# A mixture-of-experts kernel whose first tile table is made from five routing rounds instead of six

## The chip, the cores and the metric

The kernel runs on one core of a Trainium2 chip, in one launch. Its time is device microseconds of an execution; the median over several runs is compared. TensorE multiplies, VectorE, ScalarE and GpSimd compute, SyncE issues most transfers; GpSimd issues the indirect ones (rows scattered to places that a list gives).

## What is computed

32 sequences of 128 tokens with 128 features go through cross attention and then a feed-forward layer of 8 experts, of which each token uses two. The matrices, cut to what matters:

```python
x = x + xattn(layernorm(x), ctx, masks, Wq, Wkv, Wc)     # 16 heads of 8
xf = layernorm(x).reshape(4096, 128)
logits = xf @ router_w.T                                 # 8 experts
top_vals, top_idx = top_k(logits, 2); probs = softmax(top_vals)
for e in range(8):
    w = sum(where(top_idx == e, probs, 0), axis=-1)
    h = gelu(xf @ w1[e].T + b1[e])                       # 512 wide
    out += w * (h @ w2[e].T + b2[e])
x = x + out
```

## The kernel before

**Attention, in slots.** Slots `s = 0..36` (`LAST_SLOT` = 36) run one sequence each, as a pipeline: slot `s` takes the maxima of sequence `s`, the exponentials of `s - 3`, the weighted values of `s - 4` and the projection and residual of `s - 5`. Each engine has its own program of these slots; semaphores join them.

**Routing, in rounds.** Four sequences make a round, eight rounds in all. VectorE finds the two best experts of every token (`top_of` to `pick`), their ranks (`row_ranks`, from a small product on TensorE, `rank`), the row numbers and the gate shares (`row_indices`, `share_sum`, `share_first`, `share_second`), each step in a slot of its own (`routing(s, lag)`). GpSimd scales (`row_scale`, `scale_gap`, `share_ratio`), and scatters the normalised rows to a buffer in HBM, `dispatch_d`, sorted by expert: eight indirect transfers of 128 rows a round (`send_row`, L708), through `send_next`, spread over the slots by `SENDS`. The last round, 7, ends behind the attention: `route_last` (19 VectorE instructions) runs before the first tile, and its scatters go out between tiles, one after tiles 8, 11, ... 29 (`LAST_SENDS_AT`, every third).

**Experts, in tiles.** 71 tiles of 128 rows each: SyncE loads a tile's weights (`load_w1`, L529, six ahead) and its rows (`load_tile`, L523), TensorE turns the rows (`turn_tile`, L1236), multiplies (`up`, L1245), VectorE adds the bias (`add_bias`, L1784), ScalarE takes the GELU, TensorE multiplies again (`down`, L1254), VectorE adds (`sum_y`, L1791), ScalarE gates, and GpSimd scatters the result to `result_d` (`store_tile`: `wait_taker`, L793, and the indirect transfer, L794). Every engine does tile after tile, with `between(t)` behind tile `t` for what is left of the routing.

**Two tables.** Which expert and which row a tile starts at is worked out on VectorE, on one partition, in chained small instructions (`link`: each waits for the one before). `table_first` makes it for the first `FIRST` = 40 tiles from the counts of six rounds (20 links, three parts, in slots 33 to 35; L1531 to L1555). Only full tiles are taken from six rounds, so `FIRST` is 48 - 8. `table_second` makes the other 31 (`REST`) when round 7 is counted (30 links in ten parts behind tiles 6 to 15). SyncE waits for the first table (L534), loads the expert and row numbers of eight tiles into registers (`table_values`, L409, at every eighth tile; TensorE and VectorE do so for the expert numbers), issues two weight loads, and waits for the scatters of rounds 3 to 5 (`rows_gone`, L378) before the first row load. Before tile 40 it waits for the second table, for the scatters of rounds 5 to 7 and for padding rows, which `store_pad` writes behind tiles 24 to 31.

**The end.** When the first 55 tiles are stored, the results of the first six rounds are loaded and added between tiles; those of the last two follow behind tile 70.

Of the kernel before, what the change touches and what calls it, by code (L numbers as in the profile page):

```python
# [16 lines left out]
P = 128  # L17
# [28 lines left out]
SENDS_LAST = {0: 3, 1: 3, 2: 2}  # L46
# [6 lines left out]
FIRST_ROUNDS = 6  # L53
FIRST_BATCHES = FIRST_ROUNDS * GB
FIRST = FIRST_BATCHES * SEQ * TOPK // P - EXPERTS
REST = TILES - FIRST
OLD_TILES = FIRST + EXPERTS + 7
FIRST_GROUPS = FIRST_BATCHES // GB
# [5 lines left out]
PADS_AT = 24  # L64
LAST_SENDS_AT = 8
# [12 lines left out]
TABLE_STEPS = FIRST_STEPS + 30  # L78
# [14 lines left out]
def xattn_ffn(nc, x, ctx_t, mask, mask_t, wq_t, wkv_t, wc_t, router_t, w1_t, b1, w2_t, b2, out):  # L93
    stack = ExitStack()
    with stack:
# [78 lines left out]
        tile_no_i = sb("tile_no_i", [1, FIRST], I32)  # L174
# [18 lines left out]
        def carve(region):  # L193
            at = [0]

            def take(words):
# [9 lines left out]
        lone = carve(take(2 * TOKENS // P + FIRST + 2 * TILES + 8 * EXPERTS + 2 * EXPERTS * (TOKENS // P) + 12 * EXPERTS + 1  # L206
                          + 2 * max(FIRST * EXPERTS, REST * 2 * EXPERTS) + 2 * FIRST)[0:1])
        tile_lim, tile_no = lone(2 * TOKENS // P), lone(FIRST)
        expert_of, start_of = (lone(TILES).bitcast(I32) for _ in range(2))
# [8 lines left out]
        expert_f, start_f = lone(FIRST), lone(FIRST)  # L218
# [14 lines left out]
        first_total_ps, total_ps = feed[:, GT - EXPERTS:GT], tail[:, GT - EXPERTS:GT]  # L233
        rank_ps = [(tail if r == ROUND - 1 else feed)[:, 0:GB * EXPERTS] for r in range(ROUND)]
# [183 lines left out]
        def _(sp):  # L418
# [120 lines left out]
            sp.wait_ge(sexp_done, UNITS * FIRST_BATCHES)  # L539
# [42 lines left out]
        def _(pool):  # L582
# [69 lines left out]
            def constants():  # L652
# [4 lines left out]
                nc.gpsimd.iota(tile_no_i[:], [[1, FIRST]], base=0, channel_multiplier=0).then_inc(iotas_made, 1)  # L657
# [69 lines left out]
            for s in range(LAST_SLOT + 1):  # L727
# [27 lines left out]
                if r is not None:  # L755
                    scale_gap(r)
                    if r >= FIRST_ROUNDS:
                        share_ratio(r)
                n = 0
                for lag, count in SENDS.items():  # L760
                    r = routing(s, 3 + lag)
                    if r is not None and r < FIRST_ROUNDS - 1:
# [5 lines left out]
                if s - LAST_SLOT + len(SENDS_LAST) > 0:  # L768
                    for _ in range(SENDS_LAST[s - LAST_SLOT + len(SENDS_LAST) - 1]):
                        send_next(FIRST_ROUNDS - 1)  # L770
# [35 lines left out]
        def _(act):  # L806
# [119 lines left out]
            for s in range(LAST_SLOT + 1):  # L926
# [45 lines left out]
                if r is not None and r < FIRST_ROUNDS:  # L972
# [50 lines left out]
        def _(pe):  # L1023
# [139 lines left out]
            for s in range(LAST_SLOT + 1):  # L1163
# [19 lines left out]
                if r is not None:  # L1183
# [5 lines left out]
                    elif r == FIRST_ROUNDS - 1:  # L1189
                        pe.wait_ge(v_copied, GROUPS)  # L1190
# [68 lines left out]
            def between(t):  # L1259

                if t == 1:
                    rank(ROUND - 1)
                if t == 4:
                    pe.wait_ge(carried, ROUND)
                    routed(pe, ROUND - 1, RANKS_STEP)
                    nc.tensor.matmul(total_ps, ones_b[:], carry[:, ROUND, :], start=True, stop=True).then_inc(total_done, 1)
# [21 lines left out]
        def _(dve):  # L1288
# [240 lines left out]
            def table_first(part):  # L1529
# [16 lines left out]
                if part == 2:  # L1546
                    link(nc.vector.tensor_scalar(steps_at[:, 0:EXPERTS], whole, -float(P), float(REGION), ALU.mult, ALU.add))
                    link(nc.vector.tensor_tensor(first(passed), spread(tile_no, EXPERTS), by_tile(ends[1][:, 0:EXPERTS], FIRST), ALU.is_ge))
                    link(nc.vector.tensor_reduce(expert_f, first(passed), AX.X, ALU.add))
                    link(nc.vector.tensor_copy(expert_of[:, 0:FIRST], expert_f))  # L1550
                    link(nc.vector.tensor_tensor(first(passed2), first(passed), by_tile(steps_at[:, 0:EXPERTS], FIRST), ALU.mult))
                    link(nc.vector.tensor_reduce(start_f, first(passed2), AX.X, ALU.add))
                    link(nc.vector.scalar_tensor_tensor(out=start_of[:, 0:FIRST], in0=tile_no, scalar=float(P), in1=start_f,
# [3 lines left out]
            for s in range(LAST_SLOT + 1):  # L1557
# [14 lines left out]
                late = r is not None and r < FIRST_ROUNDS - 1  # L1572
# [79 lines left out]
                if r is not None and r >= FIRST_ROUNDS - 1:  # L1652
# [4 lines left out]
                if s == LAST_SLOT - 4:  # L1657
                    dve.wait_ge(sexp_done, UNITS * FIRST_BATCHES)
# [15 lines left out]
            def route_last(r):  # L1674
                row_stats2(BATCH - 1)
                top_of(r, 0)
                row_moments2(BATCH - 1)
                mark_equal(r, 0)
                row_var2(r)
                mark_number(r, 0)  # L1680
                first_number(r, 0)
                choose(r, 0)
                mask_first(r)
                top_of(r, 1)
                mark_equal(r, 1)
                mark_number(r, 1)
                first_number(r, 1)
                choose(r, 1)
                pick(r)
                top_gap(r)  # L1690
                sum_round(r)
                carry_on(r)

            def between(t):

                r = ROUND - 1
                if t == 1:
                    norm_rows(r)
                if t == 2:
# [150 lines left out]
```

## Time and profile before

| what | value |
|---|---|
| median of 3 runs | 381.74 us (380.43 to 382.9) |
| the profiled execution | 384.18 us, its span 382.4 us |
| TensorE busy | 313.0 us, 82% of the span |
| VectorE, ScalarE, GpSimd busy | 253.7, 232.8, 233.5 us |
| mean granted TensorE clock | 0.921 of 2.4 GHz |
| chain that ended last | PE 41%, POOL 22%, issue 15%, DVE 8%, SP's queue 6% |

The span is the time from the first to the last instruction of one profiled execution. Busy time says what an engine did, not what the kernel waited for; that is read from the order of the instructions around a gap. In the profile PE is TensorE's matrix products, PEld its weight loads, DVE VectorE, ACT ScalarE, POOL GpSimd, SP SyncE; SPq is SyncE's transfer queue. L708 is line 708 of the kernel.

### The profile page before, as it was taken

What the parts mean: (1) busy time and instruction counts of PE and PEld (TensorE: products, weight loads), DVE (VectorE), ACT (ScalarE), POOL (GpSimd) and SP (SyncE); (2) the same over time, 40 slices, a digit from 0 to 9 for tenths busy, and PEclk for the clock granted to TensorE, in tenths of its full rate; (3) what the DMA queues carried; (4) which work ended last, traced back from release to release, by engine and by line L of the source; (5) the groups of instructions that cost most, each with busy time, mean ns of one, the idle gap of its engine ahead of it and who ended that gap; (6) DMA issues with size and microseconds to landing.
All of it is one profiled execution on the core that took longest, in us unless ns stands there. A gap on an engine that the chain in (4) does not pass through costs nothing.

```text
span 382.4 us, 11565 instructions
## 1 busy us (share of the span) xinstructions
PE 313.0 (82%) x3720; PEld 254.6 (67%) x3720; DVE 253.7 (66%) x755; ACT 232.8 (61%) x566; POOL 233.5 (61%) x385
## 2 busy tenths in 40 slices
PE   1738689798997979797988089899999999999940
PEld 1214367566666657575766079889999999998930
DVE  5736278868888889788868826685455555556752
ACT  1332278569787888878788046556666666666520
POOL 6643146442487786858486786577877666665550
PEclk9966579889999999999999669999999999999985
DMA  7669963547474453532030385564976767659946
GB/s 188 120 189 177 248 160 107 139 54 189 117 194 133 144 168 101 159 103 76 19 83 30 99 261 184 173 209 155 281 234 210 222 189 222 209 172 344 289 120 192
DMA packets 62282, 63.74 MB, mean 167 GB/s; under 512 B 14157, under 2 KB 46308, under 8 KB 62064
## 3 DMA queue, kind: packets, MB, share of 16 engines
q1 hardware_dynamic: 55168, 50.59, 48.0%
q0 software_dynamic: 4320, 8.47, 6.4%
q10 hardware_dynamic: 2736, 3.94, 3.3%
q8 instruction: 32, 0.52, 0.6%
q14 instruction: 26, 0.21, 0.2%
HBM read 37.65 MB, written 11.88 MB: 130 GB/s over the span
## 4 chain that ended last, share of the span: by engine, by line
PE 41%; POOL 22%; issue 15%; DVE 8%; SPq 6%; DMA 4%; ACT 2%; DVEq 0%; POOLq 0%; ACTq 0%
PE sexp L1254 15%; PE smax L1245 14%; POOL dispatch_d L708 12%; SPq L450 5%; PE smax L1050 3%; DVE shift L1325 2%; PE tail L1094 2%; POOL rstd L668 2%; DMA mask_cols<-mask_t_dram 1%; POOL qpart L625 1%; DMA stacks<-result_d 1%; POOL shift L632 1%; POOL xq L620 1%; DVE probs L1784 1%; DVE stats L1297 1%
## 5 line engine op out<-in xcount | busy, mean ns | idle before, releaser
L1325 DVE TENSOR_REDUCE shift<-smax 128x4 f32<-128x512 f32 x128 | 86.8, 683 | 39.3 <-PE smax L1050 38.3
L794 POOL DMA_INDIRECT result_d<-y_out,stacks x71 | 70.7, 995 | 31.5 <-issue 29.7
L708 POOL DMA_INDIRECT dispatch_d<-rows_out,row_i x64 | 63.6, 993 | 34.2 <-DVE rows_out L1454 16.8
L879 ACT ACTIVATE probs<-sexp 128x512 f32<-128x512 f32 x128 | 74.2, 592 | 14.4 <-PE sexp L1058 13.5
L1254 PE MATMUL sexp<-w_sb,probs 128*128 x568 | 76.4, 278 | 3.3 <-ACT probs L992 3.1
L1245 PE MATMUL smax<-probs,w_ring 128*128 128x128 f32 x568 | 77.7, 281 | 1.7 <-ACT probs L988 1.0
L1784 DVE TENSOR_TENSOR probs<-smax,b_cols 128x512 f32<-128x512 f32 x71 | 49.1, 691 | 42.2 <-PE smax L1245 38.8
L1254 PEld LDWEIGHTS sexp<-w_sb,probs 128*128 128x128 f32 x568 | 69.2, 192 | 6.0 <-issue 5.9
L1245 PEld LDWEIGHTS smax<-probs,w_ring 128*128 128x128 f32 x568 | 70.7, 196 | 3.3 <-issue 2.6
L992 ACT ACTIVATE probs<-probs 128x512 f32<-128x512 f32 x71 | 44.8, 631 | 38.4 <-DVE probs L1784 37.9
L1050 PE MATMUL smax<-stacks 64*128 64x128 bf16 x512 | 49.7, 231 | 12.2 <-DMA stacks<-shift_t 4.9
L1050 PEld LDWEIGHTS smax<-stacks 64*128 64x128 bf16 x512 | 30.4, 99 | 36.1 <-DVE shift L1325 15.8
L1058 PE MATMUL sexp<-stacks 64*128 64x128 bf16 x512 | 47.6, 226 | 0.0
L1094 PE MATMUL tail<-probs,values 128*32 128x128 f32 x1024 | 36.3, 285 | 0.3 <-ACT probs L879 0.3
L1791 DVE TENSOR_TENSOR probs<-sexp,b_sb 128x128 f32<-128x128 f32 x71 | 20.6, 290 | 21.4 <-PE sexp L1254 21.4
L997 ACT ACTIVATE y_out<-probs,stacks 128x128 f32<-128x128 f32 x71 | 28.3, 399 | 4.1 <-DVE probs L1791 4.0
L1058 PEld LDWEIGHTS sexp<-stacks 64*128 64x128 bf16 x512 | 29.1, 97 | 0.9 <-issue 0.2
L1094 PEld LDWEIGHTS tail<-probs,values 128*32 128x32 f32 x1024 | 27.1, 113 | 3.7 <-ACT probs L879 0.5
L632 POOL TENSOR_TENSOR shift<-shift 128x16 f32<-128x16 f32 x32 | 7.0, 219 | 35.8 <-DVE shift L1325 35.4
L793 POOL TENSOR_TENSOR wait_taker<-zero 128x1 f32<-128x1 f32 x71 | 14.2, 200 | 14.3 <-ACT y_out L997 13.8
L988 ACT ACTIVATE probs<-prep 128x128 f32<-128x128 f32 x36 | 9.9, 274 | 16.3 <-PE prep L1236 15.8
L1236 PE MATMUL prep<-ident_wide,stacks 128*128 128x128 f32 x36 | 10.1, 282 | 8.9 <-DMA stacks<-dispatch_d 8.9
(213 smaller groups left out, 504.0 us busy)
## 6 DMA issues: line engine op xcount, KB each, us to landing
w_ring<-w_t_dram SPq DMA_DIRECT2D x71, 256.0 KB, 3.6
stacks<-kpart SPq DMA_DIRECT2D x48, 128.0 KB
stacks<-qpart SPq DMA_DIRECT2D x48, 128.0 KB
stacks<-dispatch_d SPq DMA_DIRECT2D x71, 65.0 KB, 3.2
stacks<-result_d ACTq DMA_DIRECT2D x12, 256.0 KB, 4.5
w_sb<-w_t_dram SPq DMA_DIRECT2D x8, 256.0 KB
out_dram<-xw SPq DMA_DIRECT2D x8, 256.0 KB, 3.2
ctx<-ctx_t_dram SPq DMA_DIRECT2D x7, 256.0 KB, 2.9
```

The costliest lines, as they stand in the source:

```text
L708: nc.gpsimd.indirect_dma_start(out=dispatch_d, out_offset=bass.IndirectOffsetOnAxis(ap=row_i[r % RR][:, k, b:b + 1], axis=0), in_=rows_out ...
L794: nc.gpsimd.indirect_dma_start(out=result_d, out_offset=bass.IndirectOffsetOnAxis(ap=xg[r][:, D + 1:D + 2].bitcast(U32), axis=0), in_=y_ou ...
L879: nc.scalar.activation(dst, sexp[hp][:], ACT.Exp).then_inc(exp_done, 1)
L992: nc.scalar.activation(hidden[i], biased[i], ACT.Gelu).then_inc(gelu_done, 1)
L997: nc.scalar.activation(y_out[r][:], y_sum[i], ACT.Copy, scale=xg[r][:, D:D + 1]).then_inc(y_gated, 1)
L1050: return nc.tensor.matmul(smax[hp][:, i, :], qstack[g][rows, 4 * m + i, ks], kstack[g][rows, 4 * m + i, ks], start=True, stop=True)
L1058: return nc.tensor.matmul(sexp[hp][:, i, :], kstack[g][rows, 4 * m + i, ks], qstack[g][rows, 4 * m + i, ks], start=True, stop=True)
L1094: last = nc.tensor.matmul(tail[32 * j:32 * (j + 1), c * SEQ:(c + 1) * SEQ], values[n // GB % 2][:, n % GB, h, :], probs[n % 2][:, h * SEQ: ...
L1245: last = nc.tensor.matmul(up_ps[i][:, c * P:(c + 1) * P], w1_ring[t % WRING][:, c * P:(c + 1) * P], xg_t[i], start=True, stop=True)
L1254: last = nc.tensor.matmul(down_ps[i], hidden[i][:, c * P:(c + 1) * P], w2_sb[:].rearrange("p e c d -> p (e c d)")[:, bass.ds(e * FF + c * ...
L1325: nc.vector.tensor_reduce(shift4[n % 2][:, hp, 0, 4 * m:4 * m + 4], smax[hp][:], AX.X, ALU.max, negate=True).then_inc(max_taken, 1)
L1784: nc.vector.tensor_tensor(biased[i].rearrange("p (c t) -> p c t", c=FC), up_ps[i].rearrange("p (c t) -> p c t", c=FC), bias, ALU.add).then ...
```

## The change

The first table is made from five rounds, so it holds 40 - 8 = 32 tiles; the second holds 39. The steps move accordingly:

- the first count is taken on TensorE in slot 30 instead of 33, and the three parts of the first table run in slots 31 to 33 (`BATCH - 1` to `BATCH + 1`);
- SyncE waits for the scatters of rounds 2 to 4 before the first row load;
- round 5 is routed like the earlier ones: its row numbers and shares come in slot 33, and its eight scatters in slots 33 to 36 (1, 2, 3, 2);
- two of round 6's eight scatters go out before the first tile and six behind tiles 0 to 5; round 7's go out behind tiles 9, 11, ... 23;
- round 7's gap and ratio on GpSimd move behind tile 3, `route_last` is cut in three parts behind tiles 0, 1 and 2, and its later steps move to tiles 3 to 7;
- the second table runs behind tiles 8 to 25 in 18 pieces, with 33 links instead of 30: tiles of the first six rounds must still come before the others, so the count at six rounds is now worked out there;
- the padding rows go behind tiles 16 to 23;
- each row of the table begins at a multiple of eight words.

The diff, cut to its core:

```diff
-SENDS_LAST = {0: 3, 1: 3, 2: 2}
-FIRST_ROUNDS = 6
-FIRST = FIRST_BATCHES * SEQ * TOPK // P - EXPERTS
-OLD_TILES = FIRST + EXPERTS + 7
+FIRST_ROUNDS = 5
+OLD_ROUNDS = 6
+OLD_BATCHES = OLD_ROUNDS * GB
+FIRST = FIRST_ROUNDS * GB * SEQ * TOPK // P - EXPERTS
+MOST = -(-max(FIRST, REST) // 8) * 8
+TABLE = -(-TILES // 8) * 8
+OLD_TILES = OLD_BATCHES * SEQ * TOPK // P + EXPERTS - 1
-PADS_AT = 24
-LAST_SENDS_AT = 8
+PADS_AT = 16
+SENDS_BEFORE = 2
+LAST_SENDS_AT = 9
+TABLE_AT = 8
...
-        expert_of, start_of = (lone(TILES).bitcast(I32) for _ in range(2))
+        expert_of, start_of = (lone(TABLE)[:, 0:TILES].bitcast(I32) for _ in range(2))
...
@@ gpsimd
-            for _ in range(TOPK * GB):
-                send_next(FIRST_ROUNDS)
+            for _ in range(SENDS_BEFORE):
+                send_next(ROUND - 2)
             row_scale(ROUND - 1)
             place_rows(ROUND - 1)
-            scale_gap(ROUND - 1)
-            share_ratio(ROUND - 1)
 
             def between(t):
-                n, off = divmod(t - LAST_SENDS_AT, 3)
+                if t < TOPK * GB - SENDS_BEFORE:
+                    send_next(ROUND - 2)
+                if t == 3:
+                    scale_gap(ROUND - 1)
+                    share_ratio(ROUND - 1)
+                n, off = divmod(t - LAST_SENDS_AT, 2)
                 if off == 0 and 0 <= n < TOPK * GB:
                     send_next(ROUND - 1)
@@ tensor, the slots
                     if r == FIRST_ROUNDS:
                         pe.wait_ge(table_steps, 1)
-                    elif r == FIRST_ROUNDS - 1:
-                        pe.wait_ge(v_copied, GROUPS)
+                    elif r > FIRST_ROUNDS:
+                        routed(pe, r - 1, RANKS_STEP)
                     rank(r)
...
-                if s == ROUTE_AT + GB * FIRST_ROUNDS:
+                if s == ROUTE_AT + GB * FIRST_ROUNDS + 1:
                     pe.wait_ge(carried, FIRST_ROUNDS)
-                    routed(pe, FIRST_ROUNDS - 1, RANKS_STEP)
+                    pe.wait_ge(v_copied, GROUPS)
@@ vector, the slots
-                late = r is not None and r < FIRST_ROUNDS - 1
+                late = r is not None and r < OLD_ROUNDS
...
-                if LAST_SLOT - 3 <= s < LAST_SLOT:
-                    table_first(s - LAST_SLOT + 3)
+                if BATCH - 1 <= s < BATCH + 2:
+                    table_first(s - BATCH + 1)
@@ vector, the tiles
             def between(t):
                 r = ROUND - 1
-                if t == 1:
+                if t < 3:
+                    route_last(r, t)
+                if t == 3:
                     norm_rows(r)
-                if t == 2:
+                if t == 5:
                     row_ranks(r)
                     row_terms(r)
-                if t == 3:
+                if t == 6:
                     row_numbers(r)
                     row_indices(r)
-                if t == 4:
+                if t == 7:
                     share_sum(r)
                     share_first(r)
                     share_second(r)
-                if 6 <= t < 16:
-                    table_second(t - 6)
+                if 0 <= t - TABLE_AT < 18:
+                    table_second(t - TABLE_AT)
...
-            route_last(ROUND - 1)
             dve.wait_ge(bias_loaded, 32)
             experts = table_values(mybir.EngineType.DVE, expert_of, 0, EXPERTS - 1)
```

## Rows read from the trace of the kernel before

**Rows 1.** Stretches: length, busy us of PE, PEld, DVE, ACT, POOL, clock, DMA share, GB/s.

```profile
212.00:214.00 2.00, 0.00 (x0) 0.00 (x0) 1.79 (x8) 0.00 (x0) 1.72 (x3) 0.74 0.12 35
...
226.00:228.00 2.00, 2.00 (x21) 1.92 (x20) 0.98 (x2) 0.94 (x3) 1.74 (x2) 0.85 0.87 279
```

**Rows 2.** Timeline, PE: start, us, engine, line, operation, out<-in, count [idle before, releaser]; transpositions 0, 32.

```profile
220.51 0.45 PE L1236 MATMUL prep<-ident_wide,stacks 128*128 128x128 f32 x1 [8.93 <-DMA stacks<-dispatch_d]
...
288.38 0.27 PE L1236 MATMUL prep<-ident_wide,stacks 128*128 128x128 f32 x1
```

**Rows 3.** Waits of SyncE's queue from 195 us on: total, times, longest.

```profile
SPq L409 <- DVE stacks L1553: 14.1, 1, 14.1
```

**Rows 4.** Timeline, SyncE's queue: the first weight loads and row loads.

```profile
215.65 0.88 SPq L529 DMA_DIRECT2D w_ring<-w_t_dram  x2
218.21 1.20 SPq L523 DMA_DIRECT2D stacks<-dispatch_d  x2
```

**Rows 5.** Timeline, VectorE: slots 32 to 36, then tiles 0, 5 and 8.

```profile
198.60 0.26 DVE L1330 RECIPROCAL denom<-heads 128x16 f32<-128x16 f32 x1 [1.99 <-PE heads L1110]
...
203.34 0.14 DVE L1534 COPY stacks<-feed 1x8 f32<-1x8 f32 x1
...
210.10 0.28 DVE L1547 TENSOR_SCALAR stacks<-stacks 1x8 f32<-1x8 f32 x1
...
212.77 0.19 DVE L1553 SCALAR_TENSOR_TENSOR stacks<-stacks 1x40 int32<-1x40 f32 x1
...
214.92 0.21 DVE L1454 TENSOR_TENSOR rows_out<-rows_out,ratio 128x4 f32<-128x4 f32 x1
...
218.89 0.17 DVE L1412 TENSOR_TENSOR carry<-carry,round_sum 128x8 bf16<-128x8 bf16 x1
223.68 0.69 DVE L1784 TENSOR_TENSOR probs<-smax,b_cols 128x512 f32<-128x512 f32 x1 [4.62 <-PE smax L1245]
...
235.29 0.69 DVE L1784 TENSOR_TENSOR probs<-smax,b_cols 128x512 f32<-128x512 f32 x1
...
242.54 0.69 DVE L1784 TENSOR_TENSOR probs<-smax,b_cols 128x512 f32<-128x512 f32 x1 [1.22 <-issue]
```

**Rows 6.** Timeline, GpSimd, ahead of the tiles and at tiles 0 and 5.

```profile
202.14 1.04 POOL L668 TENSOR_TENSOR rstd<-var_eps,minus_half 128x4 f32<-128x4 f32 x1 [1.43 <-DVE var_eps L1350]
...
204.07 1.05 POOL L708 DMA_INDIRECT dispatch_d<-rows_out,row_i  x1 [0.61 <-issue]
...
228.75 0.22 POOL L691 TENSOR_TENSOR scaled_gap<-gap,rstd 128x4 f32<-128x4 f32 x1
...
230.03 0.19 POOL L793 TENSOR_TENSOR wait_taker<-zero 128x1 f32<-128x1 f32 x1
...
239.07 0.18 POOL L793 TENSOR_TENSOR wait_taker<-zero 128x1 f32<-128x1 f32 x1 [0.20 <-ACT y_out L997]
```

**Rows 7.** Timeline, GpSimd, a dispatch scatter between two tiles, then the next two tiles.

```profile
246.92 0.99 POOL L794 DMA_INDIRECT result_d<-y_out,stacks  x1 [0.52 <-issue]
...
249.19 0.22 POOL L793 TENSOR_TENSOR wait_taker<-zero 128x1 f32<-128x1 f32 x1
...
250.59 0.22 POOL L793 TENSOR_TENSOR wait_taker<-zero 128x1 f32<-128x1 f32 x1
```

**Rows 8.** Stretches of the three first-table parts, VectorE's table instructions alone: their sum.

```profile
sum 6.76, DVE 5.97; mean DVE 1.99
```

**Rows 9.** Timeline, GpSimd: the last dispatch scatter.

```profile
290.67 0.96 POOL L708 DMA_INDIRECT dispatch_d<-rows_out,row_i  x1 [0.30 <-ACT y_out L997]
```

**Rows 10.** Timeline, SyncE's queue: the row load of tile 40.

```profile
297.30 0.33 SPq L523 DMA_DIRECT2D stacks<-dispatch_d  x1
```

**Rows 11.** Part 6 of the page: issues, KB each, median us from issue to landing.

```profile
stacks<-dispatch_d SPq DMA_DIRECT2D x71, 65.0 KB, 3.2
```

**Rows 12.** Timeline, VectorE and GpSimd: the longest dispatch scatter.

```profile
254.05 0.66 DVE L1757 TENSOR_TENSOR stacks<-stacks 1x496 f32<-1x496 f32 x1
254.14 1.41 POOL L708 DMA_INDIRECT dispatch_d<-rows_out,row_i  x1 [0.31 <-issue]
```

More of the change, by code:

```diff
@@ L77 @@
 PADS_STEP = FIRST_STEPS + 2
-TABLE_STEPS = FIRST_STEPS + 30
+TABLE_STEPS = FIRST_STEPS + 33
 def bf16_parts(value):
@@ L233, in xattn_ffn @@
         first_total_ps, total_ps = feed[:, GT - EXPERTS:GT], tail[:, GT - EXPERTS:GT]
+        old_total_ps = tail[:, GT - 2 * EXPERTS:GT - EXPERTS]
         rank_ps = [(tail if r == ROUND - 1 else feed)[:, 0:GB * EXPERTS] for r in range(ROUND)]
@@ L761, in _ @@
                     r = routing(s, 3 + lag)
-                    if r is not None and r < FIRST_ROUNDS - 1:
+                    if r is not None and r < OLD_ROUNDS:
                         for _ in range(count):
@@ L971, in _ @@
                 r = routing(s, 3)
-                if r is not None and r < FIRST_ROUNDS:
+                if r is not None and r < OLD_ROUNDS:
                     share_ratio(r)
@@ L1651, in _ @@
                     row_numbers(r)
-                if r is not None and r >= FIRST_ROUNDS - 1:
+                if r is not None and r >= OLD_ROUNDS:
                     row_indices(r)
@@ L1672, in _, with route_last @@
                         row_moments(4)
[L1674 to L1692, printed above, removed]
+            def route_last(r, part):
+                if part == 0:
+                    row_stats2(BATCH - 1)
+                    top_of(r, 0)
+                    row_moments2(BATCH - 1)
+                    mark_equal(r, 0)
+                    row_var2(r)
+                    mark_number(r, 0)
+                if part == 1:
+                    first_number(r, 0)
+                    choose(r, 0)
+                    mask_first(r)
+                    top_of(r, 1)
+                    mark_equal(r, 1)
+                    mark_number(r, 1)
+                if part == 2:
+                    first_number(r, 1)
+                    choose(r, 1)
+                    pick(r)
+                    top_gap(r)
+                    sum_round(r)
+                    carry_on(r)
             def between(t):
                 r = ROUND - 1
-                if t == 1:
+                if t < 3:
+                    route_last(r, t)
+                if t == 3:
                     norm_rows(r)
-                if t == 2:
+                if t == 5:
                     row_ranks(r)
                     row_terms(r)
-                if t == 3:
+                if t == 6:
                     row_numbers(r)
                     row_indices(r)
-                if t == 4:
+                if t == 7:
                     share_sum(r)
@@ L1728, in table_second @@
                     link(nc.vector.tensor_tensor(count, last_row[0:1, :], first_row[0:1, :], ALU.subtract))
-                if part == 1:
+                if part in (1, 3):
+                    if part == 3:
+                        link(nc.vector.tensor_copy(count, old_total_ps[0:1, :]))
                     link(nc.vector.tensor_tensor(over[:, :, 0, :], spread(count, TOKENS // P),
@@ L1732, in table_second @@
                                                  ALU.is_gt))
+                if part == 2:
                     link(nc.vector.tensor_reduce(ceil_new, over[:, :, 0, :], AX.X, ALU.add))
+                if part == 4:
+                    link(nc.vector.tensor_reduce(floor_ceil[:, :, 0], over[:, :, 0, :], AX.X, ALU.add))
                     link(nc.vector.tensor_tensor(tiles_of[:, 0:EXPERTS], floor_ceil[:, :, 0], done, ALU.subtract))
-                if part == 2:
+                if part == 5:
                     link(nc.vector.tensor_tensor(tiles_of[:, EXPERTS:], ceil_new, floor_ceil[:, :, 0], ALU.subtract))
```

60 lines of the change are left out of this document (29 added, 31 removed).

## The prediction

> **What bounds the kernel now.** I read the stretches of time first, then SyncE's waits, then the orders of TensorE, SyncE, GpSimd and VectorE around the change. The stretches show where TensorE has nothing to do: from 212 us on it is busy 0.00 us, its granted clock is at 0.74 on the way to the lower of its two levels, 1.2 GHz, and only in 226 to 228 us is the mean back at 0.85 [rows 1]. The first transposition of a tile starts at 220.51 us and ends a wait of 8.93 us for a load of dispatched rows [rows 2]. SyncE's waits name the first reason why that load is late, 14.1 us for the table [rows 3], and its queue shows the second: the first two weight loads at 215.65 us, 2.69 us after the table's last instruction ended (212.77 + 0.19), and the first two row loads only at 218.21, after the last scatter of round 5 [rows 4, 5]. So the gap is the table first, the scatter next, and then the load itself. After that TensorE runs on to transposition 32 at 288.38 us [rows 2].
>
> The other thing to see is GpSimd. From its row_scale at 202.14 us to its first tile at 230.03 it has hardly a pause: sixteen scatters and the arithmetic of two rounds [rows 6]. Every tile then asks it for one scatter more. Where it is behind, a tile costs it 1.40 us (249.19 to 250.59), and a dispatch scatter put between two tiles 1.28 us (from 247.91, the end of the scatter before, to 249.19) [rows 7].
>
> **The change, part by part.** *The earlier start.* With 32 tiles from five rounds SyncE needs the scatters of rounds 2 to 4, all issued by the end of slot 32, and the 20 table links stand in slots 31 to 33 instead of 33 to 35. In slot 33, where the first of the three parts began at 203.34 us, the third now runs; its seven links took 2.9 us (210.10 to 212.96), and with half a microsecond more ahead of it the table ends near 206.7 [rows 5]. Add the 2.69 us and 0.88 for two weight loads: the row loads go out near 210.3. By the old distance from load to transposition (218.21 to 220.51) tile 0 is turned near 212.6, some 8 us earlier [rows 2, 4]. The links themselves take 6.76 us with their waits [rows 8]. I cost their move at nothing: slots 34 and 35 are rid of them, and in slot 32 VectorE idles 1.99 us before a normalisation [rows 5]. Uncovered, they cost 6.76 us; that is the far bound.
>
> *VectorE ahead of tile 0.* Round 6's shares ended at 215.13 us (214.92 + 0.21); the 19 instructions of route_last followed to 219.06, and the first add_bias ran at 223.68, waiting for TensorE. Now route_last stands behind add_bias. VectorE still ends round 6's shares at about 215.4 (they wait for a ratio from GpSimd), reads the expert numbers (the 1.22 us of idle time before the add_bias at 242.54 is such a read) and runs add_bias 0 at about 216.6, 7.1 us earlier [rows 5]. Part of that goes back: the 3.9 us of route_last (215.13 to 219.06) now lie between tiles 0, 1 and 2. From add_bias 0 to add_bias 5 I take 12.4 us where it was 11.6 (223.68 to 235.29): some of the old 11.6 were waits at the low clock, and route_last fills them [rows 1, 5]. Add_bias 5 is then at 229.0, 6.3 us earlier. From there to transposition 32 it was 53.1 us (235.29 to 288.38 [rows 2, 5]). The second table is longer by three links but cut so that a piece fits behind sum_y, while the reads of expert numbers at tiles 8, 16 and 24 all fall beside routing or a table piece; I take gain and loss as equal, the read's 1.22 us as the bound to either side. Left alone, transposition 32 would come at 282.1 us.
>
> *GpSimd's sends.* None of GpSimd's work is saved; six of round 6's eight scatters and the gap and ratio of round 7 move behind tile 0. Ahead of it they cost 6 x 1.28 and 1.28 us (228.75 to 230.03), so GpSimd reaches tile 0 at 230.03 - 7.7 - 1.3 = 221.0 us [rows 6, 7]. One term goes the other way: round 5's shares come one slot later, behind the variance for which row_scale waited until 202.14, so the first scatter starts near 203.5 and row_scale follows; the two are done at about 205.9, where it was 205.1 (204.07 + 1.05) [rows 6]. That gives 221.8. This slide isn't in the trace: it lies between nothing and some 3 us (all but a part of the links ahead of it); I take 0.8, since four instructions of about 0.2 us stand between.
>
> From there to the last scatter of round 7, now behind tile 23, GpSimd owes 24 tiles x 1.40 = 33.6, 14 scatters x 1.28 = 17.9, and the gap and ratio, 1.3: 52.8 us, ending at 274.6. It is behind throughout: today it takes tile 5 at 239.07, 3.8 us after that tile's add_bias; after the change it gets there at 221.8 + 5 x 2.68 + 1.3 = 236.5, 7.5 us after add_bias [rows 5, 6].
>
> *The new gate.* SyncE waits for exactly that last scatter before it loads tile 32. The same wait stands before tile 40 today and shows its price: the last scatter ended at 291.63 us (290.67 + 0.96), and the row load went out at 297.30, 5.67 us later, the read of two table rows and a weight load included [rows 9, 10]. Row loads land 3.2 us after issue in the median [rows 11]: 300.5. Today that is hidden: at the mean of 2.1 us a tile (220.51 to 288.38) tile 40 is due near 305 [rows 2]. After the change tile 32 can be turned at 274.6 + 5.67 + 3.2 = 283.5 us, and is wanted at 282.1: a wait of 1.4 us. The sum is 288.38 - 283.5 = 4.9 us won. Behind tile 32 there are no scatters of rows or table pieces any more, and the tail is the same, so the 4.9 us stay to the end.
>
> *The padding* puts both rows of the table on whole groups of eight words. The read of 1.22 us was of the expert row, which began on such a group already; SyncE reads both rows ahead of need except at the gate, whose 5.67 us hold both reads. If the other row became free that were 1.2 us; I take nothing.
>
> *A rule that speaks against the change.* One scatter in the tile phase took 1.41 us instead of 0.96; it started at 254.14, beside a table link of VectorE at 254.05 [rows 9, 12]. The Trainium skill, page SBUF — State Buffer, section SBUF: two separate sides, says that GpSimd cannot write the descriptors of its DMAs while VectorE runs certain two-port operations (an fp32 copy inside SBUF is its example), and gives 620 ns growing to about 3100. By that figure 14 scatters would lose about 35 us, an estimate from that page; the trace agrees with the direction in this one scatter and not with the size.
>
> **The rivals.** (A) *No wait at tile 32.* If GpSimd's line is 1.4 us shorter, the early start is kept whole: 6.3 us. For it: the slide may be nothing, and a row load has landed in 2.3 us. Against: the line has no slack. Time 381.74 - 6.3 = 375.4. (B) *VectorE is late anyway.* The 3.9 us of route_last add in full to the 11.6 of the first tiles, so add_bias 5 comes at 216.6 + 11.6 + 3.9 = 232.1, and the read at tile 24 costs its 1.22 us behind a reduction: transposition 32 at 232.1 + 53.1 + 1.2 = 286.4, behind the gate; 2.0 us won, 379.7. For it: in the first tiles nothing is queued ahead to hide a late add_bias. (C) *Scatters beside VectorE's work are slowed*, by 0.45 us each as in the one case (1.41 - 0.96) [rows 9, 12]. Fourteen make 6.3 us on GpSimd's line; the gate moves to 289.8, 1.4 us later than transposition 32 now: 383.1, slower. It decides from 11 slow ones of the 14 on. Against: most scatters beside links kept their 0.96. (D) *The links are not covered in slots 31 to 33*: 6.76 - 4.9 = 1.9 us slower, 383.6; against it speaks that the same links leave the slots just behind. For an earlier start that isn't had at all, the table or round 4's scatters would have to end after 215; nothing in the rows does that.
>
> **How the numbers follow.** The profiled execution took 384.18 us with a span of 382.4; less 4.9 that is 379.3. The median of the runs, 381.74, lies 2.4 below it, so I predict 376.8 on that scale. My chances: the forecast 0.50 (its own range 375.3 to 378.3, 1.5 us of GpSimd's line to either side), A 0.20, B 0.18, C 0.07, D 0.05. The range 374.2 to 380.2 holds the forecast, most of A and B, and leaves C and D out. About 1%, 3.8 us, is what a measurement of this kernel can tell from no change. Faster by more: four fifths of the forecast, A, a little of B, 0.62. Within it: the rest of both, most of C and D, 0.34. Slower by more: C or D at some 1.4 times its price (8.7 us of loss), 0.04.
>
> **What would show it.** Right: TensorE turns tile 0 near 212.6, add_bias 0 runs near 216.6, GpSimd begins its tiles near 222 and ends round 7 near 275 without a pause, and before tile 32 SyncE waits for scatters and TensorE some 1 to 3 us for the load. A shows as no wait there; B as tile 32 wanted only after 284; C as many scatters over 1.2 us; D as a last attention product after 213. The prediction is wrong if GpSimd's line is paced by something else than itself, or if the start doesn't move.

## The result and the profile after

The changed kernel takes 373.84 us (median of ten runs, 371.07 to 376.78), the kernel before 380.82 us in the ten runs beside it (378.61 to 384.68): 0.9818 of its time, 95% interval 0.9781 to 0.9855, so about 7.0 us less. The forecast was 4.9 us less, and 376.8 us; 373.84 lies 0.4 us under the lower end of its range.

The profiled execution took 378.13 us with a span of 376.4. It is 4 us above the median, and one has to know why before reading it: the attention itself ends some us earlier or later from one execution to the next. All distances that are compared below therefore begin at the last row maximum of the attention (the last reduction of 512 columns on VectorE, in slot 31) and end at the transposition of the last tile. VectorE's and TensorE's timelines have both ends, first in the kernel before:

```profile
194.50 0.68 DVE L1325 TENSOR_REDUCE shift<-smax 128x4 f32<-128x512 f32 x1
...
363.14 0.27 PE L1236 MATMUL prep<-ident_wide,stacks 128*128 128x128 f32 x1
```

That is 168.64 us. The timeline of the changed kernel, with the rows that answer to [rows 2] and [rows 4 to 10], engine by engine:

```profile
195.41 0.68 DVE L1331 TENSOR_REDUCE shift<-smax 128x4 f32<-128x512 f32 x1
...
206.46 0.18 DVE L1559 SCALAR_TENSOR_TENSOR stacks<-stacks 1x32 int32<-1x32 f32 x1
...
214.62 0.17 DVE L1460 TENSOR_TENSOR rows_out<-rows_out,ratio 128x4 f32<-128x4 f32 x1
216.35 0.69 DVE L1799 TENSOR_TENSOR probs<-smax,b_cols 128x512 f32<-128x512 f32 x1 [1.57 <-PE smax L1250]
...
228.33 0.69 DVE L1799 TENSOR_TENSOR probs<-smax,b_cols 128x512 f32<-128x512 f32 x1 [0.81 <-PE smax L1250]
...
234.29 0.17 DVE L1448 TENSOR_SCALAR index<-ratio 128x4 f32<-128x4 f32 x1 [0.86 <-POOL ratio L701]
...
203.87 0.99 POOL L713 DMA_INDIRECT dispatch_d<-rows_out,row_i  x1 [2.23 <-DVE rows_out L1460]
...
221.91 0.18 POOL L798 TENSOR_TENSOR wait_taker<-zero 128x1 f32<-128x1 f32 x1
...
274.33 0.96 POOL L713 DMA_INDIRECT dispatch_d<-rows_out,row_i  x1 [0.30 <-issue]
...
208.17 0.88 SPq L534 DMA_DIRECT2D w_ring<-w_t_dram  x2
209.41 1.20 SPq L528 DMA_DIRECT2D stacks<-dispatch_d  x2
...
269.26 0.33 SPq L528 DMA_DIRECT2D stacks<-dispatch_d  x1
278.27 0.33 SPq L534 DMA_DIRECT2D w_ring<-w_t_dram  x1
278.79 0.64 SPq L528 DMA_DIRECT2D stacks<-dispatch_d  x1
...
213.13 0.30 PE L1241 MATMUL prep<-ident_wide,stacks 128*128 128x128 f32 x1 [0.96 <-DMA stacks<-dispatch_d]
214.15 2.05 PE L1250 MATMUL smax<-probs,w_ring 128*128 128x128 f32 x8 [0.72 <-ACT probs L993]
...
278.29 0.27 PE L1241 MATMUL heads<-ident_wide,stacks 128*128 128x128 f32 x1
...
281.58 0.33 PE L1241 MATMUL prep<-ident_wide,stacks 128*128 128x128 f32 x1 [1.23 <-DMA stacks<-dispatch_d]
...
356.69 0.27 PE L1241 MATMUL prep<-ident_wide,stacks 128*128 128x128 f32 x1
```

From 195.41 to 356.69 it is 161.28 us, 7.4 us less than before and close to the 7.0 of the medians. Tile 0 is turned at 213.13, after a wait of 0.96 us for its rows. The last scatter of round 7 ends at 275.29, SyncE issues the row load of tile 32 at 278.79, TensorE turns the tile at 281.58 after its wait. SyncE's queue and TensorE, in the view of waits (total, times, longest), answer to [rows 3]:

```profile
SPq L383 <- DMA dispatch_d<-rows_out,row_i: 7.1, 1, 7.1
...
SPq L414 <- DVE stacks L1559: 6.9, 1, 6.9
...
PE prep L1241 <- DMA stacks<-dispatch_d: 2.2, 2, 1.2
```

The wait for the first table is halved (14.1 before). TensorE's wait of 8.93 us for the first rows [rows 2] is down to 0.96; its other wait for rows, 1.23 us, is the one at tile 32. SyncE stands 7.1 us before tile 32 for the scatters. What has not got better is the clock. The stretches around the first tile (columns as in [rows 1]):

```profile
212.00:214.00 2.00, 0.47 (x3) 0.14 (x1) 0.00 (x0) 0.56 (x2) 1.90 (x3) 0.98 0.84 261
214.00:216.00 2.00, 1.85 (x9) 1.88 (x9) 0.52 (x3) 0.00 (x0) 1.50 (x3) 0.50 0.96 295
216.00:218.00 2.00, 1.54 (x7) 1.17 (x7) 1.48 (x8) 1.54 (x2) 1.23 (x2) 0.50 0.88 288
```

It still falls to 0.50, 1.2 GHz, just when the first tiles run.

### The profile page after: what moved, and what is told of

The parts are those of the page before. It is cut to its first block, busy times and chain, and to the rows that moved or that the text cites. A ratio compares the mean times of both kernels' runs of the same rounds, so it can differ in the third digit from the quotient of the medians.

```text
span 376.4 us, 11570 instructions
## 1 busy us (share of the span) xinstructions
PE 316.8 (84%) x3721; PEld 257.5 (68%) x3721; DVE 252.6 (67%) x758; ACT 232.5 (62%) x566; POOL 234.1 (62%) x385
## 4 chain that ended last, share of the span: by engine, by line
POOL 29%; PE 29%; issue 19%; DVE 7%; SPq 7%; DMA 6%; ACT 2%; POOLq 0%; ACTq 0%; DVEq 0%
POOL dispatch_d L713 14%; PE sexp L1259 9%; PE smax L1250 8%; SPq L455 5%; POOL result_d L799 4%; DVE shift L1331 3%; PE smax L1055 3%; PE tail L1099 2%; POOL rstd L673 2%; POOL wait_taker L798 2%; DMA mask_cols<-mask_t_dram 1%; DMA stacks<-result_d 1%; POOL qpart L630 1%; POOL shift L637 1%; POOL xq L625 1%
## 5 line engine op out<-in xcount | busy, mean ns | idle before, releaser
L1055 PE MATMUL smax<-stacks 64*128 64x128 bf16 x512 | 50.8, 235 | 9.7 <-DMA stacks<-shift_t 3.2
L1099 PE MATMUL tail<-probs,values 128*32 128x128 f32 x1024 | 37.2, 289 | 0.3 <-ACT probs L884 0.3
L798 POOL TENSOR_TENSOR wait_taker<-zero 128x1 f32<-128x1 f32 x71 | 14.9, 209 | 11.5 <-ACT y_out L1002 10.9
L1789 DVE TENSOR_TENSOR xw<-xw,stacks 128x512 f32<-128x512 f32 x16 | 11.0, 687 | 7.6 <-DMA stacks<-result_d 7.3
```

The lines of the kernel that those rows point to most:

```text
L1055: return nc.tensor.matmul(smax[hp][:, i, :], qstack[g][rows, 4 * m + i, ks], kstack[g][rows, 4 * m + i, ks], start=True, stop=True)
L1099: last = nc.tensor.matmul(tail[32 * j:32 * (j + 1), c * SEQ:(c + 1) * SEQ], values[n // GB % 2][:, n % GB, h, :], probs[n % 2][:, h * SEQ: ...
```

## The experiments

My theory after the result was: GpSimd's line, up to the last scatter of round 7, holds tile 32; and the read of the two table rows, which the padding made cheaper, lies on the path twice. All runs in one table, us from the last row maximum, and the ratio to the kernel before where it was timed:

| kernel | tile 0 turned | add_bias 5 | tile 16 turned | last scatter ends | tile 32 turned | tile 70 turned | ratio (95%) |
|---|---|---|---|---|---|---|---|
| before | 26.0 | 40.8 | 61.3 | 97.1 | 93.9 | 168.6 | 1 |
| changed | 17.7 | 32.9 | 53.1 | 79.9 | 86.2 | 161.3 | 0.982 (0.978 to 0.986) |
| e1, the same | 17.9 | 33.1 | 53.2 | 80.1 | 86.1 | 161.7 | 0.976 (0.970 to 0.982) |
| e2, no padding | 19.2 | 34.2 | 54.4 | 81.2 | 88.6 | 163.3 | 0.986 (0.981 to 0.990) |
| e3, reads ahead of gate | 18.0 | 33.0 | 53.1 | 79.9 | 85.1 | 159.9 | 0.979 (0.974 to 0.983) |
| e4, scatter each tile | 18.1 | 32.5 | 52.6 | 69.9 | 84.3 | 158.9 | 0.970 (0.964 to 0.976) |
| e5, padding alone | 26.8 | 40.8 | 61.4 | 97.2 | 93.9 | 168.6 | 0.999 (0.996 to 1.003) |
| e6, scatters late | 18.2 | 33.0 | 53.2 | 85.4 | 91.7 | 168.6 | |
| e7, route_last whole | 17.5 | 36.0 | 55.8 | 82.6 | 89.2 | 164.0 | |
| e8, table in pairs | 18.5 | 33.3 | 54.3 | 80.0 | 87.4 | 162.0 | |
| e9, four words | 17.7 | 32.0 | 52.6 | 79.5 | 85.5 | 161.0 | |
| e10, rows before weights | 17.1 | 31.8 | 52.6 | 69.7 | 84.5 | 159.1 | 0.976 (0.971 to 0.981) |
| e11, kept busy | 19.6 | 32.6 | 52.7 | 69.7 | 84.5 | 159.2 | 0.977 (0.972 to 0.982) |
| e12, ratio sooner | 17.1 | 31.0 | 50.2 | 69.2 | 82.1 | 157.2 | 0.970 (0.965 to 0.974) |

Three profiles of what turned out to be equal kernels (changed, e1, e9) span 161.0 to 161.7; differences under 0.7 us in that column are not read. Each distance is of one profile. The ratios can't rank the kernels with the new order: the same kernel came out at 0.982 and at 0.976.

**e1: the yardstick.** No edit.

> The changed kernel as it is, the yardstick for the runs beside it: 373.8 us by every theory. Its profile should again show the last scatter of round 7 end near 275 us, SyncE's row load of tile 32 some 3.5 us later and TensorE waiting 1 to 1.5 us for tile 32.

The distances came again: last scatter to row load 3.3 us, TensorE's wait at tile 32 was 0.68 us, with a further 0.45 at tile 33.

**e2: is the padding worth nothing?**

```diff
-TABLE = -(-TILES // 8) * 8
+TABLE = TILES
```

> The changed kernel with the table rows not padded: the second row begins at word 7 of a group of eight again. Theory P (padding makes the read of the second row cheaper, by some 1.1 us a read): SyncE's pair of reads takes 2.5 us in place of 1.4 us, the first row loads go out 2.7 us after the table's last link instead of 1.5, the row load of tile 32 comes 4.6 us after the last scatter instead of 3.5, and the end is 1.1 us later: 374.9. Theory Q (padding is worth nothing; the 5.67 us that the kernel before needed from the last scatter to the row load of tile 40 held SyncE's own queue, which issued the row load of tile 39 only at 293.23): distances of 1.5 and 3.5 us as in the changed kernel, 373.8.

Theory P. The timeline of e2 (VectorE's last table link, SyncE's first loads, the last scatter, SyncE at tile 32, TensorE at tile 32, GpSimd at tile 0):

```profile
201.19 0.18 DVE L1559 SCALAR_TENSOR_TENSOR stacks<-stacks 1x32 int32<-1x32 f32 x1
...
204.13 0.88 SPq L534 DMA_DIRECT2D w_ring<-w_t_dram  x2
205.37 0.33 SPq L528 DMA_DIRECT2D stacks<-dispatch_d  x1
...
270.38 0.96 POOL L713 DMA_INDIRECT dispatch_d<-rows_out,row_i  x1 [0.30 <-issue]
...
275.49 0.33 SPq L534 DMA_DIRECT2D w_ring<-w_t_dram  x1
276.01 0.33 SPq L528 DMA_DIRECT2D stacks<-dispatch_d  x1
...
278.76 0.33 PE L1241 MATMUL prep<-ident_wide,stacks 128*128 128x128 f32 x1 [2.12 <-DMA stacks<-dispatch_d]
...
217.92 0.19 POOL L798 TENSOR_TENSOR wait_taker<-zero 128x1 f32<-128x1 f32 x1 [1.35 <-ACT y_out L1002]
```

From the table's end (201.37) to the first weight load 2.76 us, as in the kernel before (2.69), against 1.53 with the padding; from the last scatter's end (271.34) to the row load 4.67 us against 3.50. So a pair of reads is 1.2 us dearer, and it lies on the path twice. SyncE's two reads at the gate, in the view by source line (shortest, median and longest in ns), show where the 1.2 us are: in e2 first, then in the changed kernel.

```profile
L414 SPq TENSOR_LOAD <-stacks x2: 643/1169/1695, 272.9 to 273.6; - x2
```

```profile
L414 SPq TENSOR_LOAD <-stacks x2: 522/576/631, 276.9 to 277.6; - x2
```

The first read takes about the same, 0.64 and 0.63 us; the read of the second row takes 1.70 us without the padding and 0.52 with it. GpSimd shows the other half: without the padding it waits 1.35 us for the first tile's result, which it doesn't do in the changed kernel. The dearer read at the start moves GpSimd's whole line by 1.25 us (take of tile 0 at 27.75 us from the last row maximum instead of 26.50), and the dearer read at the gate comes on top: tile 32 is 2.4 to 3.1 us later, the end 1.6 to 2.3.

**e5: the padding without the rest.** The kernel before with its rows padded.

```diff
+TABLE = -(-TILES // 8) * 8
...
-expert_of, start_of = (lone(TILES).bitcast(I32) for _ in range(2))
+expert_of, start_of = (lone(TABLE)[:, 0:TILES].bitcast(I32) for _ in range(2))
```

> The kernel before with its table rows padded and nothing else. Distances here and below go from the last row maximum of the attention (slot 31) to the last transposition of a tile, since the attention itself differs by some us from one execution to the next: 168.6 us in the kernel before, 161.3 and 161.7 in two profiles of the changed kernel, 163.3 without the padding. Theory P (a pair of reads costs 1.2 us less, and it shows only where nothing hides it): before the first tile SyncE waits for round 5's scatters anyway and before tile 40 the rows are there early, so the first weight load comes 1.2 us sooner and the first row load does not: 168.6, time as before (ratio 1.00). Rival: the padding is worth its 1.8 us by itself: 166.8, ratio 0.995.

168.64 us again, ratio 0.9993 (0.9955 to 1.0031). The timeline of SyncE's queue in e5, whose table ended at 210.46:

```profile
212.00 0.88 SPq L530 DMA_DIRECT2D w_ring<-w_t_dram  x2
216.74 0.33 SPq L524 DMA_DIRECT2D stacks<-dispatch_d  x1
```

The read is cheaper here too (1.54 us), and SyncE then stands 3.5 us for the scatters of round 5. The same edit is worth nothing in the kernel before and about 2 us in the changed one.

**e9: must it be a whole group?**

```diff
-TABLE = -(-TILES // 8) * 8
+TABLE = -(-TILES // 8) * 8 + 4
```

> The changed kernel with the second table row four words further on: it begins at word 4 of a group of eight, where padding puts it at word 0 and the kernel before had it at word 7. If only a whole group reads cheaply: pair of reads 2.4 us at the first table (weight load 2.75 us after the last link's end), distance from the last row maximum to the last transposition 163.3 as without padding. If the half group is enough: 1.5 us and 161.5.

The half group is enough: 1.53 us from the table's end to the weight load, 161.0 us.

**e3 and e6: does the last scatter hold tile 32?** e3 takes the reads and one weight load out of the gate, e6 puts the scatters four tiles later.

```diff
                 if t == FIRST:
                     sp.wait_ge(table_steps, TABLE_STEPS)
-                    for r in range(ROUND - RR, ROUND):
-                        rows_gone(sp, r)
...
                 if t >= AHEAD:
                     load_w1(t, t % WRING, experts[in_bulk(t)])
+                if t == FIRST:
+                    for r in range(ROUND - RR, ROUND):
+                        rows_gone(sp, r)
...
```

> The changed kernel, but before tile 32 SyncE reads the two table rows and issues the weight load of tile 32 first, and waits for the scatters of rounds 5 to 7 only then. Theory G (the last scatter of round 7 holds tile 32): the reads and the weight load, 1.6 + 0.5 us, leave the path; the row load comes 1.4 to 1.6 us after the scatter, TensorE's waits at tiles 32 to 34 (1.4 + 0.4 us) go, the end is 1.4 to 1.8 us earlier: 372.0 to 372.4. Theory V (VectorE or TensorE itself sets tile 32): no change, 373.8.

```diff
-LAST_SENDS_AT = 9
+LAST_SENDS_AT = 13
```

> The changed kernel with round 7's scatters behind tiles 13, 15, ... 27 instead of 9 to 23. Theory G (the last of them holds tile 32, on a GpSimd that is behind): 4 tiles x 1.40 = 5.6 us more ahead of it, TensorE waits 1 + 5.6 = 6 to 7 us for tile 32, distance 161.5 + 5.6 = 167.1. Rival (GpSimd has slack by then): less than 3 us more.

In e3 the row load went out 1.59 us after the scatter (272.55 to 274.14) and TensorE turned tile 32 without a wait; the distance fell by 1.6 us against the mean of changed and e1, as theory G said. In e6 the gate opened 5.3 to 5.5 us later, as expected. The distance grew by 7.1, though, where 5.6 was expected. TensorE's timeline and the stretches of e6 show the rest:

```profile
284.10 0.48 PE L1241 MATMUL prep<-ident_wide,stacks 128*128 128x128 f32 x1 [6.62 <-DMA stacks<-dispatch_d]
284.37 2.00 PE L1259 MATMUL sexp<-w_sb,probs 128*128 x8
```

```profile
277.00:280.00 3.00, 0.48 (x5) 0.28 (x3) 0.71 (x2) 0.45 (x2) 2.65 (x5) 1.00 0.23 73
280.00:283.00 3.00, 0.00 (x0) 0.00 (x0) 0.00 (x0) 0.00 (x0) 0.60 (x1) 0.90 0.29 87
283.00:285.00 2.00, 0.90 (x4) 0.89 (x5) 0.00 (x0) 0.39 (x2) 0.00 (x0) 0.50 0.86 258
...
287.00:289.00 2.00, 2.00 (x12) 2.00 (x11) 0.69 (x1) 0.57 (x3) 1.08 (x2) 0.50 0.96 327
289.00:291.00 2.00, 2.00 (x19) 2.00 (x19) 0.56 (x2) 1.25 (x3) 0.28 (x2) 0.94 0.71 182
```

During the wait of 6.62 us the clock fell to 0.50 and stayed there to about 289 us, some 5 us into the work. From tile 32 to tile 35 it took 8.22 us instead of the 6.04 of e3: this wait cost its own length and then the clock.

**e4: a scatter behind every tile.**

```diff
-                n, off = divmod(t - LAST_SENDS_AT, 2)
+                n, off = divmod(t - LAST_SENDS_AT, 1)
```

> The changed kernel with round 7's eight scatters behind tiles 9 to 16, one a tile, instead of every second tile to 23. Theory G: the gate opens 7 tiles x 1.40 = 9.8 us earlier, no wait at tile 32, the end 1.4 to 1.8 us earlier: 372.0 to 372.4. Rival L (GpSimd's lag then costs): GpSimd is further behind at tile 17 by 7 x 0.5 = 3.5 us than now, some 11 to 12 us; SyncE's row loads wait for the store twelve tiles before, and if that starves TensorE by 1 us or more the time is 373.8 or above. Theory V: 373.8.

The gate opens 10 us earlier and the wait at tile 32 goes; 2.6 us less than the mean of changed and e1, more than the 1.4 to 1.8 expected. About 0.5 us of it stands already at add_bias 5, where the two kernels still do the same. Rival L shows as a symptom without a price: SyncE's waits for stores grow (11.1 us in 14 waits, 2.2 in 3 in the changed kernel), and TensorE doesn't wait for it.

**e7 and e8: what the two cuts are worth.** e7 runs route_last whole ahead of the first add_bias, e8 two table pieces behind each of tiles 8 to 16.

```diff
-                if t < 3:
-                    route_last(r, t)
...
+            for part in range(3):
+                route_last(ROUND - 1, part)
```

> The changed kernel with the 19 instructions of route_last ahead of the first add_bias again instead of in three parts behind tiles 0 to 2. Theory S (the cut hides most of them in waits of the first tiles): VectorE is free at 214.8 + 3.9 = 218.7 on the clock of the changed kernel's first profile, add_bias 0 comes some 2.5 to 3 us later (216.35 before), of which 0.5 us come back by add_bias 5; GpSimd waits for the first result by as much, so the gate moves too: distance 163.3 to 164.0. Rival (additive, as in case B: the 3.9 us cost the same wherever they stand): add_bias 5 and all behind it unchanged, 161.5.

```diff
-                if 0 <= t - TABLE_AT < 18:
-                    table_second(t - TABLE_AT)
+                if 0 <= t - TABLE_AT < 9:
+                    table_second(2 * (t - TABLE_AT))
+                    table_second(2 * (t - TABLE_AT) + 1)
```

> The changed kernel with the second table's 18 pieces taken two at a time, behind tiles 8 to 16. Theory W (VectorE's idle 0.9 us a tile swallows one piece and not two): the two pairs of 0.79 + 0.78 us and the first pairs with a reduction of 0.4 us no longer fit, 0.5 to 0.8 us each, transposition 31 comes 1.5 to 2.5 us later, 83 + 1.5 to 2.5 from the last maximum; TensorE's wait for tile 32 then shrinks to nothing and the end moves by 0 to 1.5 us: 161.5 to 163. Rival: the cut is worth nothing, 161.5 and a wait at tile 32 of about 1 us as now.

e7: theory S, 164.0. Add_bias 0 and add_bias 5 both came 3 us later; GpSimd waited 2.17 us for tile 0's result, the last scatter ended 2.5 to 2.8 us later. e8: theory W. Tile 31 came at 85.5 instead of 82.9 and 83.3, 2.4 us later and behind the opening of the gate, so the wait there vanished; at the end 0.5 us is left, no more than equal kernels differ by.

**e10, e11, e12: what holds the first tiles?** All three build on e4. e10 (with e3's edit) lets SyncE wait for the scatters first and then issue a row load ahead of a weight load for tiles 0 and 1; e11 gives TensorE products that nobody reads while it waits; e12 is e10 with GpSimd's ratio of round 7 two tiles sooner.

```diff
-            for t in range(AHEAD):
-                load_w1(t, t, experts[t])
             sp.wait_ge(sexp_done, UNITS * OLD_BATCHES)
             for r in range(FIRST_ROUNDS - RR, FIRST_ROUNDS):
                 rows_gone(sp, r)
+            for t in range(AHEAD):
+                load_tile(t, t, starts[t])
+                load_w1(t, t, experts[t])
...
```

> Round 7's scatters behind every tile from 9 on (as in e4), the reads and a weight load ahead of the gate (as in e3), and before tile 0 SyncE issues a tile's row load ahead of its weight load instead of two weight loads first. Theory D (tile 0 waits for its rows): the first row load goes out 12.7 us after the last row maximum instead of 14.0; TensorE waited 1.3 us for it, so tile 0 is turned 0.8 to 1.3 us earlier and the distance is 157.7 to 158.2, where e4 had 158.9. Rival (the weight load, now later by 0.5 us, is what the first product waits for, or VectorE's shares are): 158.9 or more.

```diff
+                if n == BATCH - 1:
+                    keep_busy(6)
...
+            keep_busy(10)
             turn_tile(0, 0, 0, True)
```

> As e4, with 16 products of 128 x 128 on TensorE whose result nobody reads: six ahead of the last projection of the attention and ten ahead of tile 0's transposition, in its waits of 0.9 and 1.3 us. Theory K (the granted clock falls to half at tile 0 because TensorE has little to do just before): the clock stays at 1.00 through tiles 0 to 2, whose products take 1.06 us instead of 2.05, add_bias 5 comes 1 to 2 us sooner after the last row maximum (32.5 in e4) and the distance is 157 to 158. Rival (the first tiles wait for ScalarE and VectorE whatever the clock is, or sixteen products don't hold it): 158.9, or 0.5 us more for the products themselves.

e10: tile 0 is turned 1.0 us sooner, and the end doesn't move (159.1). e11: the clock is 1.00 in every stretch from 205 to 220 us and the eight products of tile 0 take 1.13 us where e4's took 2.05. But the added products took 4.0 us together, twice what I had meant, tile 0 is turned 1.5 us later, and the end doesn't move either (159.2). Theory K holds for the clock, not for the time. The stretches of e11 at its first tiles:

```profile
211.00:213.00 2.00, 1.54 (x14) 1.34 (x14) 0.17 (x1) 0.28 (x1) 1.69 (x3) 1.00 0.96 316
213.00:215.00 2.00, 1.54 (x14) 1.26 (x12) 1.47 (x8) 1.48 (x2) 1.19 (x2) 1.00 0.70 216
```

By add_bias 1 the faster products have made good the late start (0.7 us sooner than in e4); add_bias 2, which VectorE runs without a pause behind its second part of route_last, is 0.2 us later again. What the full clock would win without the products' own delay isn't shown.

The cause of e10's miss is named by the VectorE timelines of e10 and, below it, of e12:

```profile
233.82 0.17 DVE L1451 TENSOR_SCALAR index<-ratio 128x4 f32<-128x4 f32 x1 [1.57 <-POOL ratio L704]
```

```profile
231.51 0.16 DVE L1451 TENSOR_SCALAR index<-ratio 128x4 f32<-128x4 f32 x1
```

Behind tile 7 VectorE works out round 7's shares and waits for a ratio that GpSimd makes behind tile 3, on its late line. In the changed kernel this wait is 0.86 us (234.29 above), in e4 0.85, in e10 1.57: what the start wins is waited out here. In e11, which won nothing at the start, it is 0.79.

```diff
-                if t == 3:
+                if t == 1:
                     scale_gap(ROUND - 1)
                     share_ratio(ROUND - 1)
```

> As e10, with round 7's gap and ratio on GpSimd behind tile 1 instead of tile 3. Theory R (VectorE's share of round 7, behind tile 7, waits for that ratio on a GpSimd that is behind, 0.85 us in e4 and 1.57 us in e10, and so swallowed the 0.9 us that e10's first tile was sooner): the ratio is there 2 x 2.67 = 5.3 us sooner, the wait goes, transposition 16 comes 0.7 to 1.6 us sooner after the last row maximum (52.6 in e4 and e10) and the distance is 157.5 to 158.4. Rival (another thing holds tiles 8 to 16): 158.9 to 159.2 as in e4 and e10.

Theory R: the wait is gone, tile 16 is turned at 50.2 instead of 52.6, and the distance is 157.2, a little better than expected. Of the gain at tile 16, 0.8 us stand already at add_bias 5, ahead of the wait, where equal kernels differ by as much; the other 1.7 us answer to the wait of 1.57. e12 is the fastest kernel here by its distance, 4.1 us under the changed one and 11.5 under the one before; timed, it is at 0.970, and e4 at 0.970 too.

One more thing holds the first tiles, and e10 to e12 leave it in place. ScalarE loads a table ahead of the first GELU; in the changed kernel:

```profile
216.74 1.28 ACT L997 ACT_TABLE_LOAD   x1
218.03 0.63 ACT L997 ACTIVATE probs<-probs 128x512 f32<-128x512 f32 x1
```

Add_bias 0 ended at 217.04, so the first GELU starts 1.0 us after its input is there. In the kernel before it was the same (add_bias 0 ended at 224.37, the load at 225.35), so it has no part in the difference; what moving the load ahead would win isn't shown.

## Why the prediction was right and wrong

**The order of things was right.** The table ended at 206.64 us (206.7 forecast), add_bias 0 came at 216.35 (216.6), GpSimd's first scatter of round 5 started at 203.87 (203.5), it began its tiles at 221.91 (221.8) and ended round 7 at 275.29 (274.6). Tile 32 waited, for the scatter as forecast (e3, e6), by 1.4 us as forecast (278.29 + 1.90 = 280.19 wanted, 281.58 turned); in e1 and e9 the same sum gives 0.8 and 0.9.

Two of the agreements at the start are luck. The row loads went out at 209.41 instead of 210.3, but from there to the transposition it took 3.72 us instead of the 2.30 of before, so tile 0 came at 213.13 (212.6). And add_bias 0 was to follow VectorE's shares and its read; VectorE ended the shares at 214.79 and then waited 1.57 us for TensorE, whose eight products took 2.05 us at the half clock.

**Wrong was the step "The padding", costed at nothing.** I saw that the second row's read might become cheaper, gave 1.2 us as the price, and then set it to zero because SyncE "reads both rows ahead of need except at the gate". It does not at the start either: the first read lies between the table and the first load. The price of 1.2 us was right (1.70 - 0.52, e2 and the changed kernel), though by luck: it was taken from 1.22 us in which VectorE stood idle, of which VectorE's own read, of the other row, took 0.60. It counts at the start, through GpSimd's wait for the first result, and again at the gate, and the two together are about 2 us at the end (e2). Without the padding the change wins 168.6 - 163.3 = 5.3 us, near the 4.9 of the sum. I had held the padding's effect against the kernel before, where it is nothing indeed (e5); it had to be priced in the changed kernel, where SyncE no longer waits for a scatter behind the read.

**Mis-sized was the term "5.67 us" of the gate.** Measured it is 3.50. Of the 2.17 us between them 1.2 are the padding (e2, without it: 4.67). The other 1.0 lies in the landing of the scatter, which the 5.67 of [rows 9, 10] also held. In the kernel before, SyncE had issued the row load of tile 39 at 293.23 and still waited for the scatter, as its waits from 290 to 298 us show:

```profile
SPq L378 <- DMA dispatch_d<-rows_out,row_i: 0.6, 1, 0.6
```

That wait ended at 294.2, 2.5 us after GpSimd's instruction (291.63); in the changed kernel it ended at 276.7, 1.4 us after it (275.29), in e2 1.4 and in e5 2.9. So SyncE's own queue (theory Q) is not the reason. The DMA engines were busy for 0.66 of this time before and 0.74 in e5, but for 0.14 in the changed kernel and in e2, where SyncE's loads stood still at the gate. That other transfers slow the landing fits this, but no run separates it.

**Two smaller terms.** "Left alone" I had tile 32 at 282.1 and it was wanted at 280.19, with the attention 0.9 us later. Add_bias 0 to 5 took 11.98 us instead of 12.4, and from there to tile 32 it was 51.86 instead of 53.1: "gain and loss as equal" didn't hold. The cut into 18 pieces is the likely gain: in e8, with nine, tile 31 is 2.4 us later, though nine pairs are not the ten pieces of before. That wanted tile and gate both moved by about 2 us is why the wait of 1.4 us came out right, which is luck too. And "the 4.9 us stay to the end" was almost so for what was won: of 7.7 us at tile 32 (93.9 - 86.2) 7.4 were left at tile 70. The loss lies between tiles 32 and 36, 8.2 us instead of 7.8, where SyncE sends the loads that the gate held; that these are the reason isn't shown.

**The rivals.** A (no wait) was the nearest in time, 6.3 us won, but not what happened: the wait was there. B and D did not come: tile 32 was wanted before 284, and the table's links ended on time. C did not come: in the changed kernel no scatter of rows took over 1.03 us, with the table's pieces running beside them from tile 8 to 25. The rule of the Trainium skill (page SBUF — State Buffer, section SBUF: two separate sides) that GpSimd's descriptors wait for certain operations of VectorE has a transfer of about 620 ns grow to about 3100 ns beside such an operation. The trace shows no such growth beside these pieces; whether they are operations of that kind isn't shown. The 1.41 us of [rows 12] came again in e5, and in no kernel with the new order.

**A wait that I hadn't seen** is the one behind tile 7 (e12): moving a GpSimd step behind the tiles made VectorE depend on GpSimd's lag, for 0.86 us in the changed kernel and 1.6 us once the first tiles are sooner (e10, e12).

## What to carry to other kernels

Price a part of a change in the kernel that the other parts make, not in the one that the profile shows: the padding is worth nothing alone and about 2 us in company, since the wait that hid it was removed by its neighbour. Before taking a distance over as the price of a wait, split it at the moment the wait ended: of the 5.67 us the landing of the scatter was 2.5 and the reads and loads 3.1, and both were shorter in the changed kernel, for two reasons. And when an engine runs late for a long stretch, list everything that others take from it in that stretch, the small results too: one ratio cost 1.6 us (e10, e12), as much as e3 won at the gate.

## What was unexpected of the hardware

The time from a finished table to the first load that uses its values was 2.69 and 2.76 us when the second row began at word 7 of a group of eight (before, e2), and 1.53 or 1.54 at word 0 or 4 (changed, e5, e9). The difference is SyncE's one read of the second row, eight words: 1.70 and 1.76 us at these two places (before, e2), 0.53 at the others. Only these three places were tried, so which others are dear stays open.

TensorE's clock fell to 0.50 in a wait of 6.62 us and stayed there for some 5 us of work (e6); it did not fall after waits of about 1 us amid work (e1 at tile 32). Sixteen products on nobody's behalf kept it at 1.00 through the first tiles (e11), which brought the products of tile 0 from 2.05 to 1.13 us; as they also delayed that tile by 1.5 us, the end didn't move. Why the attention ends several us apart from one execution to the next was not tried.
